# Two-tensor forms and eight added 16-bit products in the message and self stages of a graph network kernel

**Profile.** One profiled execution on the slowest core, in us unless ns is written; L12 is line 12 of the kernel. 1 busy time (PEld: TensorE's weight loads), 2 busy tenths in 40 slices (PEclk: granted clock), 3 DMA queues, 4 the chain that ended last, 5 costly groups with the idle time before them and its releaser, 6 DMA issues. The chain is left out here.

```text
span 7683.2 us, 113838 instructions
## 1 busy us (share of the span) xinstructions
PE 3085.7 (40%) x14164; PEld 2224.7 (29%) x14164; DVE 4866.2 (63%) x14883; ACT 1224.5 (16%) x3141; POOL 5373.5 (70%) x5181
## 2 busy tenths in 40 slices
PE   6653301111111111111111112138777775788776
PEld 1110001111111111111111111127666664666666
DVE  8966645545445455444554555668888886777798
ACT  0000000000000000000000001224444443444444
POOL 7777777777777777777777777767888887776000
PEclk7655555555555555555555555556666666777787
DMA  4433233333333343343333344544444443554554
GB/s 129 142 98 68 60 64 81 87 76 81 78 85 81 78 85 83 75 85 78 81 85 77 81 91 95 102 97 77 77 78 78 78 77 59 133 135 117 145 142 118
DMA packets 1240097, 697.98 MB, mean 91 GB/s; under 512 B 836746, under 2 KB 1101930, under 8 KB 1239268
## 3 DMA queue, kind: packets, MB, share of 16 engines
q0 software_dynamic: 215680, 193.40, 17.9%
q1 hardware_dynamic: 576559, 340.12, 15.3%
q10 hardware_dynamic: 447478, 161.13, 8.9%
HBM read 409.09 MB, written 304.10 MB: 93 GB/s over the span
## 5 line engine op out<-in xcount | busy, mean ns | idle before, releaser
L689 POOL DMA_INDIRECT got<-run_sums,idx x3528 | 3376.7, 957 | 1096.9 <-issue 1078.6
L1252 DVE TENSOR_TENSOR got<-got,weight 128x256 f32<-128x256 f32 x882 | 376.2, 427 | 1471.8 <-DMA got<-run_sums,idx 1470.4
L1168 DVE SCALAR_TENSOR_TENSOR sums<-sums,same,got 128x64 f32<-128x64 f32 x3528 | 1008.5, 286 | 397.6 <-DVE got L1254 39.4
L1681 PE MATMUL ps<-first_row_t 128*128 128x64 f32 x784 | 270.2, 448 | 1670.4 <-DVE first_row_t L1147 1662.3
L876 ACT ACTIVATE late<-sums,end 128x64 f32<-128x64 f32 x392 | 104.2, 336 | 4924.0 <-DVE sums L1168 4924.0
L1681 PE MATMUL ps<-late,first_row_t 128*128 128x64 f32 x784 | 270.0, 448 | 1299.6 <-DVE first_row_t L1147 1295.9
L758 POOL DMA_INDIRECT aggr_src<-xw,m_add x392 | 652.5, 1665 | 141.4 <-issue 88.5
L1681 PEld LDWEIGHTS ps<-first_row_t 128*128 128x128 f32 x784 | 196.5, 311 | 1744.1 <-DVE first_row_t L1147 1735.8
L1749 PE MATMUL ps<-lo_iota,hi_iota 128*128 128x392 f16 x1568 | 596.0, 389 | 0.0
L1681 PEld LDWEIGHTS ps<-late,first_row_t 128*128 128x128 f32 x784 | 196.4, 311 | 1373.2 <-DVE first_row_t L1147 1369.3
L1765 PEld LDWEIGHTS ps<-mean_h,xw 128*128 128x128 f32 x3136 | 552.4, 239 | 2.1 <-issue 2.0
(11 more groups left out here) (250 smaller groups left out, 7535.3 us busy)
## 6 DMA issues: line engine op xcount, KB each, us to landing
run_sums<-sums SPq DMA_DIRECT2D x882, 128.0 KB, 2.3
got<-run_sums,idx POOLq DMA_INDIRECT x3528
step_dst<-dst_vals ACTq DMA_DIRECT2D x392, 64.0 KB
late<-dst_vals ACTq DMA_DIRECT2D x392, 64.0 KB
dst_x<-step_sum ACTq DMA_DIRECT2D x784, 32.0 KB
aggr_src<-zeros ACTq DMA_DIRECT2D x28, 896.0 KB
totals<-xw SPq DMA_DIRECT2D x196, 128.0 KB, 2.2
src_x<-got SPq DMA_DIRECT2D x14, 896.0 KB, 3.8
```

What stands on the lines that cost most here:

```text
L689: pool.indirect_dma_start(got[b][:, t, :], None, table, OFF(ap=idx[b][:, t:t + 1], axis=0)).then_inc(gathered[b][t // CH], 16)
L1168: V.scalar_tensor_tensor(sums[b][:, t, :], prev, same[:, ds(g * U + t, 1)], rows_s[:, t - c * CH, :], ALU.mult, ALU.add).then_inc(scanned, 1)
L1252: V.tensor_tensor(rows_c, rows_c, bc(step_weight[:, at], D), ALU.mult).then_inc(scaled, 1)
L1681: M(ps_step[h % 2], step_hot[h % 2], step_x[h], start=True, stop=True).then_inc(step_mm, 1)
```

**Old kernel.**

- time, median of 3 runs: 7696.87 us (7691.26 to 7699.68)
- the profiled execution: 7685.0 us, span 7683.2 us
- busy share of the span: GpSimd (POOL) 70%, VectorE (DVE) 63%, TensorE (PE) 40%, ScalarE (ACT) 16%
- mean granted TensorE clock: 0.585 of full speed; 0.68 from 5,600 to 6,400 us (message stage), 0.79 and 0.75 from 6,600 to 7,000 us (self stage)
- VectorE busy, 5,600 to 6,400 us: 676.9 of 800 us; GpSimd 656.9, TensorE 635.9, ScalarE 354.1
- VectorE busy, 6,600 to 7,000 us: 306.0 of 400 us; GpSimd 311.0, TensorE 330.0, ScalarE 180.7
- a product of constants, 392 columns, in the self and node stages (L1749): 389 ns, 1568 of them

**Reference program.**

```python
def step(h, _):                                   # 10 times
    msgs = h[src] * edge_weight[:, None]
    agg = segment_sum(msgs, dst, num_segments=50000)
    return 0.9 * agg + 0.1 * x, None

def mlp(x, layers):                               # 2 layers: 128 wide, then 64 wide
    for W, b, g, beta in layers:
        x = layernorm(relu(x @ W + b), g, beta)   # eps 1e-6
    return x

def layer(nodes, edges):
    s, r = concatenate([src, dst]), concatenate([dst, src])
    h = mlp(nodes, self_layers)
    messages = mlp(concatenate([nodes[s], edges twice], -1), msg_layers)
    aggr = segment_sum(messages, r, num_segments=50000)
    return mlp(h + eps * h + aggr, node_layers)

x = rownorm(x + propagate(x))                     # eps 1e-5
x = rownorm(x + layer(x, edge_attr))
```

**Modification.** The weight of the last step's carried and masked sums is divided by 1.1, so that the rows x + h are formed as (x + h/1.1), a sum of two tensors without a factor; the row normalisation's epsilon is divided by 1.1 squared to match. In the two centrings (`row_centre`, and `u_centre` in the message and self stages) the sum of the row is first multiplied by 1/64 in an operation of its own on 128x8 numbers, and the centring is a subtraction of two tensors. That makes seven steps of `ln_step` a round in the place of six. In the message stage TensorE multiplies two constant 16-bit tensors, 248 columns, into the unused end of the bank ahead of each of the eight mean-square products of a round.

```diff
--- before.py
+++ after.py
@@ -23,6 +23,7 @@
 TRASH = NP
 K_STEPS = 10
 ALPHA = 0.1
+LAST_SHARE = (1.0 - ALPHA) / (1.0 + ALPHA)
 HIST = 80
 HIST_GROUPS = 5
 LOOK = 14
@@ -189,6 +190,8 @@
         mean_h = sb("mean_h", [P, 1])
         eps_mlp = sb("eps_mlp", [P, 1])
         eps_out = sb("eps_out", [P, 1])
+        eps_row = sb("eps_row", [P, 1])
+        mean_d = sb("mean_d", [P, 1])
         zeros = sb("zeros", [P, D])
 
         xw = sb("xw", [P, T, D])
@@ -308,7 +311,7 @@
             body(K_STEPS - 1, 0, 1)
 
         LAST = 1
-        LN = 6
+        LN = 7
 
         def rounds(eng, total, lead, tail, body, start=0):
 
@@ -520,7 +523,7 @@
                         sp.wait_ge(m_got[b], 8 * Q * (r - b))
                     sp.dma_start(m_src[b][:, :], line(in_rows)[:, at[0]]).then_inc(m_idx[b], 16)
                     if later(r, 2):
-                        sp.wait_ge(ln_step, LN * (r - 2) + 3)
+                        sp.wait_ge(ln_step, LN * (r - 2) + 4)
                     sp.dma_start(m_run[b], run_g[LAST][:, at[0], :]).then_inc(m_rows[b], 16)
                     sp.dma_start(m_xs[b], srcx_g[:, at[0], :]).then_inc(m_rows[b], 16)
                     sp.dma_start(x_in[b][:, Q:2 * Q, :], dstx_g[:, at[0], :]).then_inc(m_rows[b], 16)
@@ -741,7 +744,7 @@
                 if live(r, ROUNDS):
                     pool.wait_ge(m_idx[b], 8 * (r - b + 2))
                     if later(r, 2):
-                        pool.wait_ge(ln_step, LN * (r - 2) + 3)
+                        pool.wait_ge(ln_step, LN * (r - 2) + 4)
                     passed()
                 for t in range(Q):
                     if live(r, ROUNDS):
@@ -876,16 +879,16 @@
                         ins = nc.scalar.activation(ends[b][:, t, :], sums[b][:, t, :], ACT.Copy, scale=end9[:, g * U + t:g * U + t + 1])
                     ins.then_inc(masked, 1)
             def row_squares(at, rows_y):
-                act.wait_ge(ln_step, LN * (at - 1) + 3)
-                if later(at, 2):
-                    act.wait_ge(ln_step, LN * (at - 2) + 4)
-                nc.scalar.activation(y_sq, rows_y, ACT.Square).then_inc(ln_act, 1)
-
-            def row_dev(at):
                 act.wait_ge(ln_step, LN * (at - 1) + 4)
                 if later(at, 2):
                     act.wait_ge(ln_step, LN * (at - 2) + 5)
-                nc.scalar.activation(y_sd, y_v, ACT.Sqrt, bias=eps_out[:, 0:1], scale=1.0 / D).then_inc(ln_act, 1)
+                nc.scalar.activation(y_sq, rows_y, ACT.Square).then_inc(ln_act, 1)
+
+            def row_dev(at):
+                act.wait_ge(ln_step, LN * (at - 1) + 5)
+                if later(at, 2):
+                    act.wait_ge(ln_step, LN * (at - 2) + 6)
+                nc.scalar.activation(y_sd, y_v, ACT.Sqrt, bias=eps_row[:, 0:1], scale=1.0 / D).then_inc(ln_act, 1)
 
             def transposed_rows(net, x):
                 if net is MSG:
@@ -1058,7 +1061,7 @@
                 link(V.tensor_scalar(weight9[:, :], weight[:, :], 1.0 - ALPHA, None, ALU.mult))
                 link(V.tensor_scalar(weight90[:, :], weight[:, :], (1.0 - ALPHA) / ALPHA, None, ALU.mult))
                 link(V.tensor_tensor(same_next[:, :], dst_f[:, 0:T], dst_f[:, 1:T + 1], ALU.is_equal))
-                link(V.tensor_scalar(end9[:, :], same_next[:, :], -(1.0 - ALPHA), 1.0 - ALPHA, ALU.mult, ALU.add))
+                link(V.tensor_scalar(end9[:, :], same_next[:, :], -LAST_SHARE, LAST_SHARE, ALU.mult, ALU.add))
                 link(V.tensor_tensor(scratch[:, :], dst_f[:, 0:T], dst_f[:, T - 1:T].to_broadcast([P, T]), ALU.is_equal))
                 link(V.tensor_reduce(tail_len[:, :], scratch[:, :], AX.X, ALU.add))
                 link(V.scalar_tensor_tensor(fix_half[:, :], tail_len[:, :], -2.0, end_row[:, :], ALU.mult, ALU.add))
@@ -1185,7 +1188,7 @@
                 dve.wait_ge(carry_ps, s + 1)
                 if not (isinstance(s, int) and s == 0):
                     dve.wait_ge(carry_added, 16 * s)
-                share = 1.0 - ALPHA if isinstance(s, int) and s == K_STEPS - 1 else 1.0
+                share = LAST_SHARE if isinstance(s, int) and s == K_STEPS - 1 else 1.0
                 V.tensor_scalar(carry[:, :], ps[0][:, 0:D], share, None, ALU.mult).then_inc(carry_ready, 1)
 
             for g in range(GROUPS):
@@ -1310,7 +1313,9 @@
 
             def row_centre(at, rows_y, outs):
                 dve.wait_ge(ln_step, LN * (at - 1) + 2)
-                V.scalar_tensor_tensor(outs, bc(y_mn, D), -1.0 / D, rows_y, ALU.mult, ALU.add).then_inc(ln_step, 1)
+                V.tensor_tensor(y_mn, y_mn, mean_d[:, 0:1].to_broadcast([P, NS * Q]), ALU.mult).then_inc(ln_step, 1)
+                dve.wait_ge(ln_step, LN * (at - 1) + 3)
+                V.tensor_tensor(outs, rows_y, bc(y_mn, D), ALU.subtract).then_inc(ln_step, 1)
 
             def row_vars(at):
                 dve.wait_ge(ln_act, 2 * at - 1)
@@ -1321,7 +1326,7 @@
                 V.reciprocal(y_rs, y_sd).then_inc(ln_step, 1)
 
             def row_scale(at, rows_y):
-                dve.wait_ge(ln_step, LN * (at - 1) + 5)
+                dve.wait_ge(ln_step, LN * (at - 1) + 6)
                 V.tensor_tensor(rows_y, rows_y, bc(y_rs, D), ALU.mult).then_inc(ln_step, 1)
 
 
@@ -1358,11 +1363,18 @@
                 for m, n in both(net, x):
                     dve.wait_ge(relu_ready, n)
                     V.tensor_reduce(mn, u[b], AX.X, ALU.add).then_inc(mean_sum, NS)
+                    if net is not NODE:
+                        dve.wait_ge(mean_sum, 2 * n - NS)
+                        V.tensor_tensor(mn, mn, mean_d[:, 0:1].to_broadcast([P, NS * Q]), ALU.mult).then_inc(mean_sum, NS)
 
             def u_centre(net, x, b):
                 for m, n in both(net, x):
-                    dve.wait_ge(mean_sum, n)
-                    V.scalar_tensor_tensor(u[b], bc(mn, D), -1.0 / D, u[b], ALU.mult, ALU.add).then_inc(centred, NS)
+                    if net is NODE:
+                        dve.wait_ge(mean_sum, n + NODE[0])
+                        V.scalar_tensor_tensor(u[b], bc(mn, D), -1.0 / D, u[b], ALU.mult, ALU.add).then_inc(centred, NS)
+                    else:
+                        dve.wait_ge(mean_sum, 2 * n)
+                        V.tensor_tensor(u[b], u[b], bc(mn, D), ALU.subtract).then_inc(centred, NS)
 
             def u_vars(net, x, b):
                 for m, n in both(net, x):
@@ -1393,6 +1405,8 @@
 
             dve.wait_ge(scanned, T * K_STEPS)
             link(V.memset(msum[1], 0.0))
+            link(V.memset(mean_d[:, :], 1.0 / D))
+            link(V.memset(eps_row[:, :], EPS_OUT / (1.0 + ALPHA) ** 2))
             dve.wait_ge(tail_got, 32)
 
             def run_total(r, b):
@@ -1416,10 +1430,9 @@
 
                 if live(r, ROUNDS):
                     dve.wait_ge(m_got[b], 8 * Q * (r - b + 2))
-                    V.scalar_tensor_tensor(x_in[b][:, 0:Q, :], m_xs[b], 1.0 + ALPHA, x_in[b][:, 0:Q, :], ALU.mult, ALU.add)
+                    V.tensor_tensor(x_in[b][:, 0:Q, :], m_xs[b], x_in[b][:, 0:Q, :], ALU.add)
                     dve.wait_ge(tot_step, Q * (r + 1))
-                    V.scalar_tensor_tensor(x_in[b][:, Q:2 * Q, :], x_in[b][:, Q:2 * Q, :], 1.0 + ALPHA, m_tot[b],
-                                           ALU.mult, ALU.add).then_inc(ln_step, 1)
+                    V.tensor_tensor(x_in[b][:, Q:2 * Q, :], x_in[b][:, Q:2 * Q, :], m_tot[b], ALU.add).then_inc(ln_step, 1)
 
             def msg_scan(y, b, t):
 
@@ -1495,7 +1508,7 @@
                     if later(r, 2):
                         dve.wait_ge(x1_stored[b], 8 * (r - b))
                         dve.wait_ge(t_done, SELF[0] + NS * (r - 1))
-                    V.scalar_tensor_tensor(e_x[b], e_agg[b], 1.0 + ALPHA, e_got[b][:, :, 0:D], ALU.mult, ALU.add).then_inc(ln_step, 1)
+                    V.tensor_tensor(e_x[b], e_agg[b], e_got[b][:, :, 0:D], ALU.add).then_inc(ln_step, 1)
 
             def self_round(r, b):
                 m, o = r - 2, 1 - b
@@ -1748,6 +1761,11 @@
                 if net is not MSG:
                     M(ps[7][:, 0:T], hi_iota[:, :], lo_iota[:, :], start=True, stop=True)
 
+            def dense_msg(net, s, b):
+
+                if net is MSG:
+                    M(bank(s, b)[:, Q * QW:512], hi_iota[:, :], lo_iota[:, 0:512 - Q * QW], start=True, stop=True)
+
             def second_layer(net, x, b):
 
                 for s, m, n in items(net, x):
@@ -1762,6 +1780,7 @@
                     pe.wait_ge(sq_ready, n)
                     for t in range(Q):
                         dense(net)
+                        dense_msg(net, s, b)
                         ins = M(output(s, b)[:, t, D + 1:D + 2], sq[b][s][:, t * P:(t + 1) * P], mean_h[:, :], start=True, stop=True)
                     ins.then_inc(q_done, 1)
 
```

**Outcome.** Run time went up by 1.0%.

| | before | after |
|---|---|---|
| median | 7698.27 us (7691.26 to 7700.06, 4 runs) | 7778.53 us (7768.57 to 7783.31, 4 runs) |
| ratio | | 1.0104, 95% interval 1.0087 to 1.0122 |
| the profiled execution's span | 7683.2 us | 7781.5 us |

The kernel became 80 us (1.0%) slower. The table cuts both traces at VectorE's sums that form the input rows of a round (the first of a stage to the last).

What follows compares the result with a forecast made beforehand. VectorE and ScalarE, in one loop of 13.6 us a message round, were taken to set the pace; 7697 us plus 87 (59 message, 28 self), with a little taken off, gave 7780 us, within 7740 to 7830.

Steps and rivals of the forecast that it cites:

- VectorE and ScalarE as the loop that sets the pace: Message rounds: VectorE waits only for ScalarE's small results, ScalarE for VectorE's centred rows, one loop of 13.6 us a round.
- The two-tensor form as no gain: Sums and centrings on VectorE: both forms take 0.69 us on 128x512, so the new forms give nothing back.
- The small operations: Two 128x8 products a round on VectorE, about 0.165 us each, with two more waits: +0.63 us a round.
- The forecast's terms of 59 and 28 us: Added time of the small products: +59 us over some 94 of 98 message rounds, +28 us over some 44 of 49 self rounds.
- TensorE's products as harmless: Message rounds: eight added products cost TensorE at most 2.0 us a round, against 2.1 us idle before the first layer.
- the reserve: 0 to +30 us put on TensorE's added products in the message rounds.
- two steps behind it: TensorE in message rounds: products at most 2.0 us a round; at the low clock its squares come just in time for ScalarE.
- The way to the other side: GpSimd's descriptor writing sets the pace and is no longer stretched: 0.9 us less a message or self round, 7560 us; faster 0.11.

**Why the prediction was right: 7780 us were forecast, 7778.5 measured.**

**The main cause.** VectorE, together with the results of ScalarE that it waits for, sets the pace of the message and self stages, and the change put two more small operations a round into its queue, the multiplications of the row sums by 1/64, with waits for results just made. They lengthened a message round from 13.65 to 14.29 us and a self round from 11.75 to 12.26 us, and the two stages by 57.7 and 22.6 us, together 80 us. With those two operations taken out and all the two-tensor forms kept, the kernel took 0.9999 (0.999 to 1.0009) of the time before; with TensorE's products taken out instead, it took 1.0104 (1.0087 to 1.0121), the ratio of the whole change (1.0104).

**VectorE and ScalarE as the loop that sets the pace: held.** In the message stage VectorE waited 0.65 us a round for each of two results of ScalarE both before and after, while ScalarE's squares of the centred rows wait for the centring. So whatever lies ahead of the centring in VectorE's queue moves the whole round: in the mean over 84 rounds the centring came 0.55 us later and the reciprocal that waits for ScalarE 0.56 us later. In the self stage the wait for ScalarE's root stayed at 1.7 us a round in the same way, and the round grew by the 0.5 us by which the centring came later.

**The two-tensor form as no gain: held.** A centring of 128x512 32-bit numbers took 685 and 683 ns in the three-operand form, 682 and 691 ns in the two-tensor form in the changed kernel. The sums of the input rows took 419 ns on 128x256 in the three-operand form and 418 in the two-tensor form.

**The small operations: the size held in the message stage and was too large in the self stage.** The forecast counted 1.22 us from the start of the last reduction to the centring, 0.63 us more than the 0.59 of before. The traces show 1.15 us in the message stage and 1.09 us in the self stage, 0.55 and 0.50 us more. Each step was a little off. The wait for the reduction's result was put at 0.16 us behind its end and was 0.10; the second multiplication followed the first by 0.17 and 0.11 us, counted as 0.07; the centring followed that by 0.20 us, counted as 0.315, as if a wait behind a small operation cost as much as one behind a scan of 128x64. In the self stage nothing else was added, so 22.6 us stand where 28 were forecast. In the message stage 0.06 us a round came from elsewhere: in every other round, that is in one of the two copies of the round in the loop, the scaling of the input rows started 0.36 us and not 0.24 us behind the start of the pair of operations ahead of it. All three kernels with the two multiplications show this, with and without TensorE's products, and the one without them doesn't. The last 0.03 us of the 0.64 is spread over shifts of about 0.01 us. That it made 0.63 forecast and 0.64 measured is luck; what holds that operation back in one copy was not tried. The forecast's terms of 59 and 28 us stand against 57.7 and 22.6, 7 us too much together, and it took 4 us off their sum without a reason. So the mechanism was right, and that the total came within 2 us is luck.

**TensorE's products as harmless, with up to 30 us kept for them: the reserve was not needed, and two steps behind it missed.** The risk was that at the low clock the mean squares, which were said to come just in time, would come late for ScalarE. They were not just in time: in the kernel before, the last of them ended 5.3 us ahead of the ScalarE operation that waits for it in one round and 1.1 us in the next (0.5 us once), and after the change never less than 0.9 us ahead. These ends are modelled in a trace, but ScalarE shows no wait there either. And the products were put at 2.0 us a round at most, but took 8 x 335 ns = 2.7 us; TensorE had the room. With the products alone on the kernel before the time was 1.000 (0.999 to 1.0009) of before, though the granted clock of 5,600 to 6,200 us rose from 0.68 to 0.75. With the other parts of the change and no products it was 0.58 there, with them 0.66, at the same round (14.28 and 14.29 us). Over these clocks VectorE's waits for ScalarE stayed at 0.65 us each. The Trainium skill, in TensorE: Matmul & The Clock Gate, Part 1: The HAM clock gate, ties the granted clock to TensorE's own activity; the two pairs of runs agree in direction (0.68 to 0.75, and 0.58 to 0.66 with the products), and here the higher clock bought nothing.

**The way to the other side: GpSimd as the hidden pace, stretched by the three-operand forms and freed by the change to 7560 us, did not hold.** It looked open, as GpSimd had no pause over 0.3 us in 44 message rounds. But before the change VectorE waited for gathers only in the first message round and the first five self rounds, and GpSimd's gathers ended 7.7 to 8.9 us ahead of their use in the later message rounds and 3 to 5.5 us from the ninth self round on. Those five self rounds held 54.4 us of such waits before and 53.6 after. With the two-tensor forms and nothing added to VectorE the time stayed. The long gathers also stayed: of those from the ninth self round on 35 of 328 took about 2.0 us before and 33 of 328 with the new forms, where most take 0.94 us. The Trainium skill, in GPSIMD Engine Reference, 8. Key points, says that GpSimd contends for its shared memory interfaces with VectorE instructions that have two inputs in SBUF. Both forms read two, and the trace agrees as far as it goes: the form changed and the long gathers did not. With the round lengthened by the multiplications, the gathers ran further ahead (9.8 and 7.2 us) and GpSimd began to pause, at no cost; none of the 328 gathers took over 1.5 us there. So the long gathers came and went with where they fell in VectorE's round, and VectorE waited for none of them, in the kernel before or with the new forms alone.

**What to carry to other kernels.**

On an engine that sets the pace, an operation on 8 numbers a partition costs far more than its arithmetic: a factor that a three-operand form applied for nothing cost, as two separate multiplications, 0.5 to 0.64 us a round here. Before splitting a fused form, check in the groups by shape whether the simpler form is any faster (here 0.69 us both ways). Where such an operation must stay, put those whose inputs are oldest first: the other order of the same two operations saved 0.18 to 0.19 us a round, so the cost was not the work alone. The Trainium skill, in VectorE: DVE Perf Modes, Rules for kernel authors, says of chained operations not to fuse for speed and to minimize their count, not the semaphores. That the count matters is what this case shows, and here the fused form is what kept it low: taking it apart cost 80 us. With the same count and the same number of waits the order still made 21 us of 7763.

**What the runs showed of the hardware that was not expected.**

Two results, each with its size. An operation that waits for a result of its own engine started 0.10 us behind the end of a reduction of 128x512, 0.16 us behind a step of a scan on 128x64 and 0.03 us behind a multiplication of 128x8 (0.20 us from start to start, of which it ran 0.17), so one wait is no measure of another. And GpSimd can be busy without a pause and still not set the pace: its shortest message round is 4 x (0.98 + 1.59 + 0.60) = 12.7 us (the usual shortest gather and add, two issues of 0.30), it took 13.65, and the difference lay in gathers of 1.2 to 1.7 us and adds of 1.8 to 2.1 us that fell at the same point of VectorE's round each time. In the kernel before, the lead of the gathers (from the end of a round's last one on GpSimd to VectorE's first sum on it) was 17.5 us in the eighth round, 8.3 us in the ninth, and from the 19th on it stayed between 7.7 and 8.9 us. The gathers of about 1.7 us all began 3.1 us behind that sum, and in the self stage those of about 2.0 us 2.4 to 2.5 us behind it. Whether it is the overlap with VectorE's long operations that stretches them and so locks the two is not shown.
